# A row-reversed transpose written by VectorE's backwards copy in place of a second TensorE transpose

## The diff under test

PE makes only the plain transpose. DVE copies it to the first half of `htsb`, and writes the second half from the same half of the bank: column 0 by a copy of one column, columns 1 to 127 by a copy that reads them backwards. The semaphore for PE is raised by the last copy.

```diff
             def transposes(m, c):
                 f, image = m * S + c, raw[pair_slot(c)][:, 1, c % 2, :]
                 pe.wait_ge(raw_in[pair_slot(c)], pair_use(m, c) * 32)
                 pe.wait_ge(ht_sb, before(f))
-                pe.transpose(ps_ht[:, 0:N], image, EYE)
-                pe.transpose(ps_ht[:, N:2 * N], image, FLIP).then_inc(ht_ps, 1)
+                pe.transpose(ps_ht[:, 0:N], image, EYE).then_inc(ht_ps, 1)
...
             def transposed(m, c):
                 f = m * S + c
                 dve.wait_ge(ht_ps, done(f))
                 dve.wait_ge(h_ps, before(f))
-                cp(htsb.rearrange("p a b -> p (a b)"), ps_ht[:, 0:2 * N]).then_inc(ht_sb, 1)
+                cp(htsb[:, 0, :], ps_ht[:, 0:N])
+                cp(htsb[:, 1, 0:1], ps_ht[:, 0:1])
+                cp(htsb[:, 1, 1:N], ps_ht[:, 1:N][:, ::-1]).then_inc(ht_sb, 1)
```

## The program it belongs to

```python
x_0, x_05, x_1 = x[:, :32], x[:, 32:64], x[:, 64:]
x_0 = conv3x3(x_0, gated weights)                  # spatial branch
Fre = frft2d(x_05, alpha)                          # fractional Fourier branch
Mix = conv1x1(concat(Fre.real, Fre.imag))
IFRFT = abs(frft2d(complex(Mix), -alpha)) / (H * W)
fre = rfft2(x_1)                                   # Fourier branch
mix = conv1x1(concat(fre.real, fre.imag))
x_1 = irfft2(complex(mix))
out = x + conv3x3(concat(x_0, IFRFT, x_1)) + b
```

## Where the time went without the edit

| what | value |
|---|---|
| time, median of 3 | 3760.36 us (3759.28 to 3769.89) |
| profiled execution, own time / span | 3766.43 us / 3764.4 us |
| PE matmul busy | 3590.3 us, 95% of the span |
| PE weight load busy | 2579.8 us, 69% |
| DVE busy | 2955.3 us, 79% |
| ACT busy | 3005.4 us, 80% |
| GpSimd (POOL) busy | 1372.5 us, 36% |
| granted PE clock, mean | 0.986 of full speed |
| chain that ended last, by engine | PE 84%, ACT 9%, issue 3%, DVE 1% |
| of it L716 / L717 (the two transposes) | 2% / 1% |

### Its profile

One profiled execution on the slowest core, in us unless ns is written; L12 is line 12 of the kernel. 1 busy time (PEld: TensorE's weight loads), 2 busy tenths in 40 slices (PEclk: granted clock), 3 DMA queues, 4 the chain that ended last, 5 costly groups with the idle time before them and its releaser, 6 DMA issues.

```text
span 3764.4 us, 139385 instructions
## 1 busy us (share of the span) xinstructions
PE 3590.3 (95%) x53676; PEld 2579.8 (69%) x53676; DVE 2955.3 (79%) x8233; ACT 3005.4 (80%) x6874; POOL 1372.5 (36%) x904
## 2 busy tenths in 40 slices
PE   5799999999999999999999999999999999999887
PEld 4567777767777677777767777676777767777554
DVE  5478888788887888878788787888878788776776
ACT  3588888888888888888888888888888888888774
POOL 1033333333333333333333333333333333333434
PEclk9999999999999999999999999999999999999989
DMA  7788988888888897988889888898888889788654
GB/s 228 207 221 220 260 219 240 244 228 247 230 247 230 245 246 217 256 222 245 238 233 253 220 248 230 238 252 216 254 226 243 241 232 253 197 225 217 182 154 121
DMA packets 797826, 858.73 MB, mean 228 GB/s; under 512 B 63590, under 2 KB 661300, under 8 KB 797172
## 3 DMA queue, kind: packets, MB, share of 16 engines
q1 hardware_dynamic: 797172, 849.82, 82.3%
HBM read 576.81 MB, written 272.76 MB: 226 GB/s over the span
## 4 chain that ended last, share of the span: by engine, by line
PE 84%; ACT 9%; issue 3%; DVE 1%; POOL 1%; DMA 1%; SPq 0%; POOLq 0%; ACTq 0%; DVEq 0%
PE bank L783 36%; PE bank L724 11%; PE bank L745 10%; PE bank L709 8%; PE bank L765 4%; PE bank L733 3%; PE bank L732 3%; PE bank L760 3%; ACT arena L962 2%; PE bank L716 2%; PE bank L762 1%; PE bank L717 1%; PE bank L734 1%; POOL arena L1100 1%; ACT L983 1%
## 5 line engine op out<-in xcount | busy, mean ns | idle before, releaser
L783 PE MATMUL bank<-tb,u 96*32 96x256 f32 x27648 | 1610.4, 382 | 20.1 <-DVE arena L1325 19.8
L1100 POOL TENSOR_TENSOR arena<-arena 32x512 f32<-32x512 f32 x512 | 654.4, 1278 | 2334.1 <-ACT arena L964 2320.8
L783 PEld LDWEIGHTS bank<-tb,u 96*32 96x32 f32 x27648 | 856.4, 109 | 617.9 <-issue 88.2
L1003 ACT ACTIVATE dr<-bank,b0c 32x128 f32<-32x128 f32 x1024 | 367.3, 359 | 436.8 <-PE bank L745 425.6
L1343 DVE SCALAR_TENSOR_TENSOR arena<-dr 96x256 f32<-96x256 f32 x513 | 380.1, 741 | 365.2 <-ACT dr L983 359.2
L745 PE MATMUL bank<-arena,cur_w 128*32 128x128 f32 x12288 | 446.1, 278 | 97.1 <-ACT arena L953 87.6
L724 PE MATMUL bank<-gmat,tsb 128*128 128x256 f32 x2048 | 532.3, 383 | 2.4 <-ACT arena L992 1.1
L962 ACT ACTIVATE arena<-bank 32x384 f32<-32x384 f32 x1024 | 491.8, 480 | 40.3 <-PE bank L765 12.0
L745 PEld LDWEIGHTS bank<-arena,cur_w 128*32 128x32 f32 x12288 | 332.8, 110 | 252.3 <-ACT arena L953 195.8
L1367 DVE COPY arena<-bank 128x256 f32<-128x256 f32 x512 | 217.5, 425 | 331.8 <-PE bank L734 325.7
L1072 POOL TENSOR_TENSOR arena<-arena 128x1024 f32<-128x1024 f32 (+1 forms) x193 | 457.7, 2371 | 15.1
(11 more groups left out here) (156 smaller groups left out, 5964.4 us busy)
## 6 DMA issues: line engine op xcount, KB each, us to landing
planes<-arena SPq DMA_DIRECT2D x512, 320.0 KB, 4.4
arena<-planes SPq DMA_DIRECT2D x256, 384.0 KB
stat_raw<-in_x SPq DMA_DIRECT2D x182, 512.0 KB, 5.9
arena<-in_x SPq DMA_DIRECT2D x704, 128.0 KB, 4.6
arena<-in_x SPq DMA_DIRECT2D x176, 384.0 KB, 4.9
out<-arena SPq DMA_DIRECT2D x176, 384.0 KB, 4.3
arena<-in_x SPq DMA_DIRECT2D x256, 256.0 KB, 3.8
arena<-planes SPq DMA_DIRECT2D x256, 256.0 KB
```

The lines of the kernel that those rows point to most:

```text
L783: last = mm(bank[j * G:(j + 1) * G, w * 2 * N:(w + 1) * 2 * N], u2[:, m, dw, third * G:(third + 1) * G], tb[:, g % 2, m, 2 * quarter:2 * q ...
L1003: op = act.activation(dr[0:G, k * ROWS + r, :], ps_c0[p, 0:N], ACT.Identity, bias=b0c[0:G, 0:1])
L1100: pool.tensor_tensor(sq[G:2 * G, 0, :], sq[G:2 * G, 0, :], sq[G:2 * G, 1, :], ALU.add).then_inc(sum_sb, 1)
```

## Measured

The kernel now needs 1.0% less time.

The changed kernel took 3725.48 us (median of four, 3721.82 to 3727.92) against 3761.57 us of the kernel before: a ratio of 0.9899, 95% interval 0.9882 to 0.9917, 36.1 us less. The profiled execution took 3724.45 us, with a span of 3722.4 us.

The account below looks back on a forecast made before the run. The prediction took PE to set the pace, with ACT a close second. From 3760 us it took 36 us of saving (26 and 10) and added 11 us for DVE, giving 3735 us; it forecast 3736 us, range 3708 to 3768 us.

Parts of the forecast that it names:

- PE paces the kernel, ScalarE (ACT) second: Whole span: PE busy for 95% and filling 84% of the last-ending chain; each step's first convolution waits for ACT's normalisation.
- the transpose holds PE for 0.11 us: PE, each of 512 steps: the removed transpose's row lasts 0.27 us but holds PE 0.11 us; 56 us if all on path.
- 26 us from the 238 steps: First convolution's steps without a wait for ACT: the full 0.11 us saved in each, 26 us in all.
- 10 us more: The other steps, where weight loads wait for ACT: about a third of 0.11 us saved in each, 10 us.
- 11 us of cost for VectorE (DVE): Turns of the 16 images: DVE's longer copies charged at 2 steps of 0.35 us each, 11 us; elsewhere mostly vanishing in waits.
- the way to a slower kernel: Image turns: DVE cannot drain extra work, 8 late steps in 16 images, 45 us, ending at 3779 us; slower by over 0.3%: 0.14.

## Looking back

### Why the prediction was right, and where its terms missed

The main cause of the gain is that TensorE (PE) lost one 128x128 transpose of 0.11 us in each step, and kept that gain in the 15 of 32 steps of an image in which nothing but PE's own queue decides when the next convolution starts: 15 steps x 15 images x 0.11 us, about 25 us (the first of the 16 images is transposed in the lead-in). With PE's idle time at the turns of the images and in the last image filled by idle products, the kernels with and without the change took 3716.33 and 3741.17 us, 24.8 us apart. The rest of the measured 36.1 us, about 11 us, is TensorE's clock.

- **Where the change acts, and who decides.** The prediction said that PE paces the kernel, ScalarE (ACT) second, and that the transpose holds PE for 0.11 us, not for the 0.27 us of its row. Both held. In a step with 72 products of the last convolution the step fell by 0.11 us; in one with 48, the first convolution waits for ACT's normalised pixels, the wait grew from 0.39 to 0.50 us, and the step stayed at 6.42 us.
- **26 us from the 238 steps in which the convolution does not wait for ACT.** Right: 24.8 us.
- **10 us more, for a third of the saving in the 274 steps in which it does wait.** Wrong. The prediction's reason was that ACT there sometimes starts its own copies only when PE's transposes end. Those steps gave nothing: the weight loads of the first convolution waited 225.9 us for ACT instead of 195.8 us, and the 30.1 us more are 274 x 0.11 us, the whole saving.
- **11 us of cost for VectorE (DVE), 0.35 us in each of 2 steps at each of 16 turns.** Wrong in both factors. The added work was taken as 0.35 us a step by adding up the lengths of rows; the three copies overlap and cost 0.145 us of busy time. And it costs no time in any step: with DVE's copies alone put into the kernel before, the ratio was 1.0002 (0.9992 to 1.0011), and DVE's waits for ACT and for PE shrank by 52.8 and 20.4 us. With PE's transpose removed and DVE left with one copy as long as before, which leaves the second half unreversed, the kernel took 3731.53 us, no faster than the full change; the 6.1 us more go with a lower clock (6 of its 14 turns fall to 1.2 GHz, against 4, and its last image takes 272 us, against 265 us). So the way to a slower kernel, by DVE falling behind at the turns, did not open either.
- **The clock was in no term.** The kernel before spends more of its run at 1.2 GHz instead of 2.4 GHz. At the turn of an image PE stands still twice, for 1.2 and 2.0 us, while ACT reloads a function table, and a stretch at 1.2 GHz follows in 10 of 14 turns, each costing 1.6 us (an image takes 225.6 instead of 224.1 us). In the changed kernel both stalls are 0.11 us longer, and it pays in only 4 of 14 turns (224.0 instead of 222.4 us). Six stretches less are 10 us. The last image, which has no transposes, took 265 instead of 270 us, and the first 350 us of the run, in which the clock is still settling, differ too: so the two profiled executions lie 42.0 us apart and their clock share is larger than that of the medians. Filling the stalls, and the idle time of the last image, with idle products made the kernel before 22.7 us faster and the changed one 9.2 us. The difference of the two, 13.5 us, is a second measure of the clock's share beside the 11 us above; the medians of the kernel before in the two sets of runs differ by 2.3 us.

Which turns pay goes with alignment in time. The second stall is equally long in every turn of a kernel. In the 29 turns that pay, in the kernels before and after and the two with one half of the change, the clock falls between 0.4 us before and 1.3 us after the end of that stall. The falls of one execution lie on one even grid in time; carried on to the 27 turns that do not pay, its next point lies 1.6 to 3.0 us after the end of the stall.

The Trainium skill, page "TensorE: Matmul & The Clock Gate", section "Part 1: The HAM clock gate (the "warmup" mystery)", says that the gate has two states, 1.2 and 2.4 GHz, and that the window in which activity is judged is free-running and does not restart with the kernel. By that rule the same stall is hit or missed as an image's period falls against the window, and the trace agrees in that alike turns of one execution do and do not pay. The number of stretches also goes with the length of an image: with VectorE's half alone, and so an image of 224.1 us, 9 turns paid; with TensorE's half alone, 222.5 us, 6. That the shorter image is what made 4 out of 10 is argued from this and not shown; no run shifted the stalls in time and left the rest alone. As far as these runs go, the clock's share is luck of alignment and not a worth of the removed transpose.

The prediction's sum, 36 us of saving less 11 us of cost from 3760 us, gives 3735 us; its forecast was 3736 us. That the net of 25 us is what the work gave is luck: the saving was set 11 us too high and the cost 11 us too high as well. The measured 3725.48 us lies lower by the clock's share.

### What to carry to other kernels

What the instruction removed from the pacing engine was worth is its spacing to the next one, not its length, times the steps in which that engine was last; where another engine was last the saving was waited away in full. So count those steps in the trace and give the others nothing. Compare the granted clock of two traces before explaining a difference of a per cent, and where it differs, run both with the pacing engine's stalls filled by idle products. Stalls of one or two microseconds that recur can be worth filling even when nothing is computed: here that was worth 22.7 us of 3764, and an image grew by no more than 0.1 us.

### What the runs showed of the hardware

- A stall of TensorE of 2.0 us amid work that keeps it busy was followed by 3.4 us at 1.2 GHz in some turns (10 of 14 in the kernel before) and not in others of the same execution, at a cost of 1.6 us each. With the stall filled by idle products, no turn was.
- VectorE read PSUM columns backwards no slower than forwards: 127 reversed columns took 280 ns, 128 forward ones 292 ns (the first of the three copies, where the reversed one is the last), a single one 148 ns. The forward copy of 256 columns took 425 ns, so 128 more columns cost 133 ns. The Trainium skill, page "VectorE: DVE Perf Modes", section "The TRN2 errata — SBUF-src ops pay a fixed extra latency per instruction", gives `120 + FD/Accel` cycles at 0.96 GHz for a copy from PSUM, FD being the columns. With Accel taken as 1, estimates by it for 128 and 256 columns are 258 and 392 ns; the trace agrees on the slope and is 33 to 34 ns longer for each, and the measured times decide.
- Copies without a wait between them overlap: the one-column copy started 0.21 us after the first and the reversed one 0.07 us after that, so that the three took 0.56 us from start to end.
